# Pacing the row scatters of two halves of a routed feed-forward layer by their own landings

## The chip, the cores and the metric

One Trainium2 chip, one of its cores. The metric is the device time of one execution in microseconds (us). The kernel before takes 638.68 us (median of 3 runs, 638.65 to 639.01).

## The reference

Input x has 8 sequences of 512 tokens of 128 channels, all in float32. The block computes

```python
x = x + 0.5 * ffn(layernorm(x))      # first pass, f = 0
x = x + attn(layernorm(x))           # conv, state-space scan, gate, small MLP
x = x + 0.5 * ffn(layernorm(x))      # second pass, f = 1, same weights

def ffn(x):                          # 8 experts, the best 2 of each token, plus a shared one
    logits = xf @ gate_w + gate_b
    top_w, top_i = top_k(logits, 2); gw = softmax(top_w)
    out = sum over e: combine[:, e] * (gelu(xf @ w1[e] + b1[e]) @ w2[e] + b2[e])
    return out + gelu(xf @ ws1 + bs1) @ ws2 + bs2
```

`attn` contains a scan over time (h = h A' + x B'), done here as a ladder of short matmuls.

## The kernel before, in words

The 4096 tokens are two halves (h = 0, 1) of 2048, and each half goes through each pass (f = 0, 1): four parts (0,0), (0,1), (1,0), (1,1) of the routed work. A part is cut into 23 routed units (`R`, 16 of 256 rows and 7 of 128) and 8 shared units (`S`, 256 tokens). A unit's work is: TensorE (PE) multiplies up (step `UP`, line 1229), ScalarE (ACT) takes the gelu, PE multiplies down (`DN`, line 1244), VectorE (DVE) evacuates PSUM (line 894 for a routed unit into one of four buffers `yo`, NY = 4; line 901 for a shared unit), and for a routed unit GpSimd (POOL) scatters the 128-row blocks of `yo` to their tokens' places in DRAM (`RO`, line 699, `rows_out`, one indirect DMA of 128 rows for each block). DVE may fill a `yo` buffer again only when its last scatter has landed (`s_yo`).

Before a part's routed units can run, its tokens have to be sorted by expert. DVE works out for each token two places (`posI`, line 995), and POOL scatters the normalised tokens `XN` to `xs_dram[h]`, sorted by expert: step `SC`, function `scatter`, line 690. A part has 16 blocks of 128 tokens and two choices, so 32 indirect DMAs of 128 rows of 512 bytes (64 KB) each. They are written in 16 groups (g) of GROUP = 2. Every one raises `s_sc[h]` by 16 when it lands. SyncE's queue (SP) then loads sorted rows into `xin` (`RI`, `rows_in` of SP, line 579); its first load of a part waits for all 32 (`s_sc[h]` at 16 x 32 x the number of parts of this half scattered so far). PE turns them (`X`, line 1211), ACT copies them to `xb`, and `UP` follows. Part (1,1) has no scatter of this kind: its rows are gathered by POOL (`ON_DEMAND`, line 672).

The order of every engine's work is written by hand: `aux_order` gives each step a slot, `main_order` each unit, and `plan` merges them into one list, PLAN, which every engine walks, each taking its own steps in order. `SC` groups stand from slot 20 + 3g/2 for part (0,1), among the units 10 to 21, and from slot 141 + g/2 for part (1,0), among the shared units 64 to 68. `plan` puts `RO` of a unit seven slots behind its `UP`. So POOL's list is, in part (0,1): groups 0 to 6, RO, group 7, RO, groups 8 and 9, RO, group 10, RO, group 11, RO, groups 12 and 13, RO, group 14, RO, group 15, and then the rest of the ROs of part (0,0) (each RO here two indirect DMAs). In part (1,0) the 16 groups stand one behind the other with no RO among them, and the last RO of part (0,1) stands ahead of group 0.

`BESIDE` holds for each `SC` group the unit whose `UP` stands last ahead of it in PLAN. Before each group POOL waits until that unit's first UP bank has been filled by PE (`filled(pool, "UP", BESIDE[...], 0)`). Ahead of group 0 POOL also waits for the zeroed target, the normalised rows, the places and, in the second pass, the last `X` of the first.

Of the kernel before, what the change touches and what calls it, by code (L numbers as in the profile page):

```python
# [24 lines left out]
HALF_S = HALF_T * SUB  # L25
# [243 lines left out]
BESIDE, begun = {}, None  # L269
# [30 lines left out]
def macaron_kernel(nc, x, w1_w, w1_b, v1_w, v1_b, w2_w, w2_b, conv_w, A, Bm, Cm, ln1_g, ln1_b, ln2_g, ln2_b,  # L300
# [29 lines left out]
    with ExitStack() as ctx:  # L330
# [3 lines left out]
        def sem(name):  # L334
            return ctx.enter_context(nc.semaphore(name))
# [99 lines left out]
        s_sc = [sem(f"half{h}_scattered") for h in range(2)]  # L435
# [27 lines left out]
        def filled(eng, *key):  # L463

            b, n = FILL[key]
            eng.wait_ge(s_zfull[b], n + 1)
# [34 lines left out]
        def scatters(f, h):  # L501

            return sum((g, h) not in ON_DEMAND for g in range(f + 1))
# [122 lines left out]
        def _(pool):  # L626
# [49 lines left out]
            def scatter(f, h, g):  # L676

                if g == 0:
                    pool.wait_ge(s_zf[h], 16)
                    pool.wait_ge(s_nm, NB * f + HALF_T * (h + 1))  # L680
                    if BY_DVE["NM"]:
                        pool.wait_ge(s_nmv, NB * f + HALF_T * (h + 1))
                    pool.wait_ge(s_pos, 2 * f + h + 1)
                    if f:
                        filled(pool, "X", PART_OF[0, h][-1].m, 0)
                if BESIDE["SC", f, h, g] is not None:
                    filled(pool, "UP", BESIDE["SC", f, h, g], 0)
                for n in range(GROUP * g, GROUP * (g + 1)):
                    i, k = n // 2, n % 2
                    pool.indirect_dma_start(xs_dram[h][:, :], bass.IndirectOffsetOnAxis(posI[:, h, k, i:i + 1], 0),  # L690
                                            XN[:, HALF_S * h + i, :], None).then_inc(s_sc[h], 16)

# [10 lines left out]
            for name, *key in PLAN:  # L703
                if name == "RI" and on_demand(UNIT[key[0]]):
                    rows_in(UNIT[key[0]])
                elif name == "SC":
                    scatter(*key)
                elif name == "RO":
                    rows_out(UNIT[key[0]])
# [727 lines left out]
```

## Time and profile before

| | us |
|---|---|
| median of 3 runs | 638.68 |
| lowest, highest | 638.65, 639.01 |
| the profiled execution: device time | 636.11 |
| its span, first to last instruction | 634.3 |
| PE busy | 565.8 (89%) |
| POOL busy | 302.9 (48%) |
| ACT busy | 307.8 (49%) |
| DVE busy | 298.1 (47%) |
| mean granted TensorE clock | 0.947 |

The span in 40 slices of 15.9 us; a digit is the busy share of the slice in tenths, PEclk the granted clock of TensorE in tenths of full speed (2.4 GHz; 5 is 1.2 GHz), DMA the mean busy share of the core's 16 DMA engines:

```profile
PE   5797989998999998999698697999999689999990
POOL 3167758777732323411103782133133477777760
PEclk9598989999999999999959898999999899999996
DMA  8971164343556222200130213223142143644416
```

The scatters of part (0,0) are slices 3 to 5, those of (0,1) slices 6 to 10, those of (1,0) slices 22 to 25. A low digit of an engine costs nothing as such; what counts is who waited for whom, which the chain of waits and the timelines tell. All times below are counted from the start of the span.

### The profile page before, as it was taken

The numbers are of one execution on the slowest core, as the hardware profiler recorded it, in microseconds if no ns is written. First come the engines' busy times: TensorE is split into PE (matmuls) and PEld (weight loads), VectorE is DVE, ScalarE is ACT, GpSimd is POOL, SyncE is SP. The second block draws the span as 40 slices with busy tenths as digits, with TensorE's granted clock in tenths as the row PEclk, the third lists the DMA queues.
The fourth block names the chain that finished last, engine by engine and source line by source line (L and its number), as shares of the span: only waits on it lengthen the run. The fifth ranks groups of instructions, "written<-read, shape, count | busy, mean of one in ns | idle before, by whom it ended". The sixth has DMA issues, their size and how long they took to land.

```text
span 634.3 us, 12788 instructions
## 1 busy us (share of the span) xinstructions
PE 565.8 (89%) x3751; PEld 495.5 (78%) x3751; DVE 298.1 (47%) x1002; ACT 307.8 (49%) x779; POOL 302.9 (48%) x323
## 2 busy tenths in 40 slices
PE   5797989998999998999698697999999689999990
PEld 5686979997998777787586475688799589999990
DVE  5496436103139632374688972264445821232115
ACT  3154445555657963245246662336464255555450
POOL 3167758777732323411103782133133477777760
PEclk9598989999999999999959898999999899999996
DMA  8971164343556222200130213223142143644416
GB/s 281 372 219 52 55 196 156 118 152 126 196 172 191 72 75 71 101 31 13 54 89 25 81 42 121 100 76 104 51 133 101 51 150 108 213 142 144 137 52 194
DMA packets 75190, 76.38 MB, mean 120 GB/s; under 512 B 9426, under 2 KB 56644, under 8 KB 75124
## 3 DMA queue, kind: packets, MB, share of 16 engines
q1 hardware_dynamic: 65452, 56.45, 27.4%
q0 software_dynamic: 9312, 19.09, 9.2%
q8 instruction: 33, 0.54, 0.4%
q14 instruction: 33, 0.27, 0.1%
q10 hardware_dynamic: 360, 0.03, 0.0%
HBM read 26.64 MB, written 24.77 MB: 81 GB/s over the span
## 4 chain that ended last, share of the span: by engine, by line
PE 56%; POOL 19%; issue 9%; DVE 8%; DMA 5%; ACT 1%; DVEq 0%; SPq 0%; POOLq 0%; ACTq 0%
PE Z L1229 19%; PE Z L1244 18%; POOL sorted_x_dram L690 13%; POOL token_y_dram L699 5%; PE Z L1259 3%; PE Z L1404 3%; PE Z L1211 2%; PE Z L1393 2%; PE Z L1252 2%; PE Z L1359 2%; PE Z L1379 1%; POOL xin L672 1%; DMA xin<-normed_x_dram,fromI 1%; PE Z L1340 1%; DMA G<-token_y_dram 1%
## 5 line engine op out<-in xcount | busy, mean ns | idle before, releaser
L699 POOL DMA_INDIRECT token_y_dram<-yo,destI x156 | 156.2, 1001 | 206.2 <-DVE yo L894 169.9
L742 ACT ACTIVATE hf<-Z,colv 128x256 f32<-128x256 f32 (+1 forms) x496 | 189.3, 449 | 92.5 <-PE Z L1229 89.7
L1244 PEld LDWEIGHTS Z<-W,hf 128*128 128x128 f32 x1760 | 212.2, 193 | 13.4 <-issue 10.2
L1244 PE MATMUL Z<-W,hf 128*128 (+1 forms) x1760 | 218.8, 277 | 2.6 <-DVE yo L894 1.9
L1229 PE MATMUL Z<-xb,w1r 128*128 128x256 f32 (+1 forms) x736 | 154.6, 354 | 2.0 <-DVE yo L894 2.0
L690 POOL DMA_INDIRECT sorted_x_dram<-XN,posI x96 | 101.8, 1061 | 68.1 <-DVE posI L995 39.2
L1229 PEld LDWEIGHTS Z<-xb,w1r 128*128 128x128 f32 x736 | 123.0, 196 | 13.5 <-DVE yo L894 1.8
L894 DVE TENSOR_TENSOR yo<-Z,b2bc 128x256 f32<-128x256 f32 (+1 forms) x92 | 35.1, 383 | 187.8 <-PE Z L1244 131.8
L726 ACT ACTIVATE xb<-Z 128x256 f32<-128x256 f32 (+1 forms) x92 | 32.1, 350 | 123.1 <-PE Z L1211 121.9
L1229 PE MATMUL Z<-xfT,W 128*128 128x256 f32 x256 | 65.3, 404 | 3.1 <-DVE x_tok L901 3.1
L1229 PEld LDWEIGHTS Z<-xfT,W 128*128 128x128 f32 x256 | 50.2, 204 | 11.4 <-issue 5.0
L672 POOL DMA_INDIRECT xin<-normed_x_dram,fromI x39 | 37.5, 961 | 15.7 <-issue 14.5
L750 ACT ACTIVATE XN<-x_tok,nmr,rst 128x128 f32<-128x128 f32 x64 | 26.8, 486 | 30.1 <-DVE nmr L927 30.1
L1211 PE MATMUL Z<-ident,xin 128*128 128x128 f32 x156 | 33.7, 287 | 7.7 <-DMA xin<-sorted_x_dram 5.1
L1079 DVE SCALAR_TENSOR_TENSOR x_tok<-G,wab,x_tok 128x128 f32<-128x128 f32 x128 | 36.1, 347 | 5.7 <-DMA G<-token_y_dram 5.1
L901 DVE SCALAR_TENSOR_TENSOR x_tok<-Z,x_tok 128x256 f32<-128x256 f32 x32 | 13.4, 421 | 42.8 <-PE Z L1244 42.8
L1211 PEld LDWEIGHTS Z<-ident,xin 128*128 128x128 f32 x156 | 20.6, 148 | 14.1 <-DMA xin<-sorted_x_dram 6.4
L1252 PE MATMUL Z<-ident,XN 128*128 128x128 f32 x96 | 18.2, 325 | 13.5 <-ACT XN L750 13.3
L1252 PEld LDWEIGHTS Z<-ident,XN 128*128 128x128 f32 x96 | 13.5, 169 | 18.9 <-ACT XN L750 15.6
L1165 DVE TENSOR_TENSOR Vt<-Vt,Z 128x62 f32<-128x62 f32 (+11 forms) x26 | 10.3, 396 | 28.7 <-PE Z L1359 28.7
L1100 DVE BATCH_NORM_STATS2 stats<-x_tok 128x6 f32<-128x128 f32 x96 | 20.5, 279 | 5.4 <-DMA x_tok<-in_L_attn_x_dram 5.2
L1259 PEld LDWEIGHTS Z<-gw,xfT 128*128 128x128 f32 x128 | 22.1, 263 | 0.1
(191 smaller groups left out, 499.4 us busy)
## 6 DMA issues: line engine op xcount, KB each, us to landing
w1r<-W SPq DMA_DIRECT2D x92, 256.0 KB, 2.4
G<-token_y_dram SPq DMA_DIRECT2D x32, 256.0 KB, 3.7
xin<-sorted_x_dram SPq DMA_DIRECT2D x48, 128.0 KB
sorted_x_dram<-gel SPq DMA_DIRECT2D x2, 2496.0 KB, 12.8
W<-in_L_ffn_w_dram SPq DMA_DIRECT2D x16, 256.0 KB
token_y_dram<-yo,destI POOLq DMA_INDIRECT x156
x_tok<-in_L_attn_x_dram SPq DMA_DIRECT2D x8, 256.0 KB, 5.6
out_dram<-x_tok SPq DMA_DIRECT2D x8, 256.0 KB
```

The source lines that it names most:

```text
L672: pool.indirect_dma_start(xin[:, u.r % NI, s, :], None, xn_dram[u.h][:, :], bass.IndirectOffsetOnAxis(fromI[:, u.h, u.block + s:u.block + ...
L690: pool.indirect_dma_start(xs_dram[h][:, :], bass.IndirectOffsetOnAxis(posI[:, h, k, i:i + 1], 0), XN[:, HALF_S * h + i, :], None).then_inc ...
L699: pool.indirect_dma_start(yt_dram[u.h][:, :], bass.IndirectOffsetOnAxis(destI[:, u.h, u.block + s:u.block + s + 1], 0), yo[:, u.r % NY, s, ...
L726: nc.scalar.activation(xb[:, u.r % NXB, 0:u.w], bank("X", u.m, 0)[:, 0:u.w], ACT.Copy).then_inc(free("X", u.m, 0), 1)
L742: ins = nc.scalar.activation(hf[:, u.m % NH, c, 0:u.w], bank("UP", u.m, c // 2)[:, o:o + u.w], ACT.Gelu, bias=bias)
L894: TT(yo[:, u.r % NY, 0:u.nb], y, b2bc[:, bass.ds(e, 1), :].to_broadcast([P, u.nb, D]), ALU.add).then_inc(free("DN", u.m, 0), 1)
L1079: ins = STT(x_tok[:, i, :], G[:, j % 2, c, s, :], wab[:, c, i:i + 1], x_tok[:, i, :], ALU.mult, ALU.add)
L1211: ins = TR(bank("X", u.m, 0)[:, s * P:(s + 1) * P], xin[:, u.r % NI, s, :], ident[:])
L1229: ins = MM(bank("UP", u.m, c // 2)[:, o:o + u.w], w[:, c * P:(c + 1) * P], xt, start=True, stop=True)
L1244: ins = MM(bank("DN", u.m, 0)[:, s * P:(s + 1) * P], hf[:, u.m % NH, c, s * P:(s + 1) * P], W[:, e, 1, c * P:(c + 1) * P], start=c == 0, s ...
L1252: ins = TR(bank(name, *key, 0)[:, s * P:(s + 1) * P], src(s), ident[:])
L1259: ins = MM(bank("GT", f, h, 0)[:, s * E:(s + 1) * E], xfT[:, i * P:(i + 1) * P], gw[:], start=True, stop=True)
```

## The change

In parts (0,1) and (1,0) the wait on PE's unit ahead of each scatter group is left out. In its place POOL waits, ahead of the scatters n = 4, 8, ... 28 of the part (n counts the 32 indirect DMAs), until the semaphore of the half has counted all n scatters so far: seven waits in each of the two parts. `scatters(f, h) - 1` is 0 for (0,1) and 1 for (1,0), as half 0 has been scattered once before. Part (0,0) keeps its waits. The number, the order and the contents of the DMAs stay as they are.

```diff
--- before.py
+++ after.py
@@ -683,10 +683,12 @@
                     pool.wait_ge(s_pos, 2 * f + h + 1)
                     if f:
                         filled(pool, "X", PART_OF[0, h][-1].m, 0)
-                if BESIDE["SC", f, h, g] is not None:
+                if (f, h) not in ((0, 1), (1, 0)) and BESIDE["SC", f, h, g] is not None:
                     filled(pool, "UP", BESIDE["SC", f, h, g], 0)
                 for n in range(GROUP * g, GROUP * (g + 1)):
                     i, k = n // 2, n % 2
+                    if (f, h) in ((0, 1), (1, 0)) and n % 4 == 0 and n:
+                        pool.wait_ge(s_sc[h], 16 * (2 * HALF_S * (scatters(f, h) - 1) + n))
                     pool.indirect_dma_start(xs_dram[h][:, :], bass.IndirectOffsetOnAxis(posI[:, h, k, i:i + 1], 0),
                                             XN[:, HALF_S * h + i, :], None).then_inc(s_sc[h], 16)
```

## Rows read from the trace of the kernel before

**Rows 1.** The page: shares of the chain that ended last, by engine, by line.

```profile
PE 56%; POOL 19%; issue 9%; DVE 8%; DMA 5%; ACT 1%; DVEq 0%; SPq 0%; POOLq 0%; ACTq 0%
```

**Rows 2.** Chain that ended last, part (0,1): start us, length us, what.

```profile
112.79 0.96 POOL sorted_x_dram L690
...
149.40 2.23 DMA token_y_dram<-yo,destI
...
156.47 0.44 DVE yo L894
157.04 1.13 PE Z L1229 x8
```

**Rows 3.** The same chain, part (1,0).

```profile
340.89 0.96 POOL sorted_x_dram L690
...
384.66 2.23 DMA sorted_x_dram<-XN,posI
386.91 2.11 DMA xin<-sorted_x_dram
389.06 0.44 PE Z L1211 x2
```

**Rows 4.** Timeline of POOL, part (0,1): start us, length us, line, operation [idle before <-releaser].

```profile
83.41 0.95 POOL L690 DMA_INDIRECT sorted_x_dram<-XN,posI  x1 [4.14 <-DVE posI L995]
84.67 0.96 POOL L690 DMA_INDIRECT sorted_x_dram<-XN,posI  x1 [0.31 <-issue]
...
94.07 1.07 POOL L690 DMA_INDIRECT sorted_x_dram<-XN,posI  x1 [0.86 <-PE Z L1229]
...
101.75 1.72 POOL L699 DMA_INDIRECT token_y_dram<-yo,destI  x1 [0.31 <-issue]
...
110.26 0.96 POOL L699 DMA_INDIRECT token_y_dram<-yo,destI  x1 [0.30 <-issue]
...
144.36 0.96 POOL L690 DMA_INDIRECT sorted_x_dram<-XN,posI  x1 [0.30 <-issue]
...
178.17 0.95 POOL L699 DMA_INDIRECT token_y_dram<-yo,destI  x1 [2.11 <-DVE yo L894]
```

**Rows 5.** The scatter line in the window 340 to 390: count, durations, landing.

```profile
L690 POOL DMA_INDIRECT sorted_x_dram<-XN,posI x32: 954/958/1971, 340.9 to 384.7; - x32
...
DMA to landing us min/median/max: 2.2/2.5/3.6
```

**Rows 6.** Timeline of PE: its waits around the two parts.

```profile
144.88 2.05 PE L1244 MATMUL Z<-W,hf 128*128 x16 [0.65 <-DVE yo L894]
...
149.72 1.13 PE L1229 MATMUL Z<-xb,w1r 128*128 128x256 f32 x4 [1.39 <-DVE yo L894]
...
157.04 1.13 PE L1229 MATMUL Z<-xb,w1r 128*128 128x128 f32 x8 [0.61 <-DVE yo L894]
...
389.06 0.90 PE L1211 MATMUL Z<-ident,xin 128*128 128x128 f32 x4 [2.27 <-DMA xin<-sorted_x_dram]
```

**Rows 7.** Timeline of DVE: work beside slow scatters, and evacuations behind a scatter's landing.

```profile
104.50 4.62 DVE L1016 TENSOR_TENSOR gel<-row_no,at_row 128x1024 bf16<-128x1024 f32 x4
...
149.24 0.42 DVE L894 TENSOR_TENSOR yo<-Z,b2bc 128x256 f32<-128x256 f32 x1 [4.63 <-DMA token_y_dram<-yo,destI]
...
177.60 0.29 DVE L894 TENSOR_TENSOR yo<-Z,b2bc 128x128 f32<-128x128 f32 x1 [2.77 <-PE Z L1244]
```

**Rows 8.** Busy time by stretch: stretch, length, PE, PEld, DVE, ACT, POOL, granted clock, DMA, GB/s.

```profile
311.00:317.00 6.00, 0.67 (x6) 0.48 (x5) 4.78 (x24) 0.67 (x2) 0.96 (x1) 0.82 0.42 121
...
323.00:328.00 5.00, 5.00 (x26) 5.00 (x24) 4.27 (x27) 0.60 (x1) 0.00 (x0) 0.50 0.56 166
...
389.00:391.00 2.00, 1.92 (x9) 1.52 (x10) 0.39 (x1) 0.78 (x3) 0.00 (x0) 0.72 0.82 238
391.00:394.00 3.00, 3.00 (x10) 2.32 (x9) 0.00 (x0) 1.21 (x3) 0.00 (x0) 0.62 0.48 156
```

**Rows 9.** Timeline of SP's queue: the 24th load of sorted rows, the first of (0,1).

```profile
151.57 0.54 SPq L579 DMA_DIRECT2D xin<-sorted_x_dram  x1
```

## The prediction

> **What bounds the kernel now.** I read the shares of the chain of waits first: PE carries 56% of it and POOL 19% [rows 1]. So a change of POOL's pace costs nothing in most stretches and its full length in some, and the question is whether the two changed parts lie in those. The chain in order of time answers it. In part (0,1) it leaves PE for POOL at 112.79 and stays there, instruction behind instruction, scatters and ROs mixed, until the RO at 149.40; its landing frees a `yo` buffer, DVE evacuates, and PE goes on at 157.04 [rows 2]. In part (1,0) the chain is on POOL from the first scatter at 340.89 to the last at 384.66, whose landing after 2.23 us starts the load of sorted rows, which takes 2.11 us more; PE continues at 389.06 [rows 3]. PE's own timeline says the same: three short waits of 0.65, 1.39 and 0.61 us behind evacuations in (0,1), and one of 2.27 us for sorted rows in (1,0) [rows 6]. PE is thus just out of work when POOL delivers, in both places. Then the timeline of POOL: start to start a scatter takes 1.26 us (83.41 to 84.67), of which 0.96 is busy and 0.30 a fixed gap that is there whether or not a wait stands ahead [rows 4]. From 83.41 to past 173 POOL has no other pause than one of 0.86 us at 94.07.
>
> **What the removed waits cost.** In (0,1) exactly one of the 16 waits on PE bound: the pause of 0.86 us at 94.07, released by PE, less the usual gap of 0.30, is 0.56 us [rows 4]. In (1,0) none did: 32 scatters from 340.89 to 384.66 with a pause of 0.30 us each (the chain shows nothing else there) [rows 3]. So the removal is worth at most 0.56 us.
>
> **What an added wait costs.** The wait ahead of scatter n asks for the landing of n - 1, which was issued just before it where no RO stands between. A scatter lands 2.2 us after its start at least, 2.5 in the median, 3.6 at most [rows 5]; the last one of (1,0), with nothing behind it, took 2.23 [rows 3]. POOL resumes 0.28 us after its releaser: the evacuation of 177.60 ends at 177.89, the RO starts at 178.17 [rows 4, 7]. Start to start is then 2.23 + 0.28 = 2.51 us in place of 1.26, a cost of 1.25 a wait. With the median landing it is 2.5 + 0.28 - 1.26 = 1.52, with the longest 2.62, and with 2.2 and no time to resume 0.94. In all but the slowest cases nothing else is queued at the fourth scatter, like the last one of (1,0); so I take 1.3. The ends of the range are 0.94 and 2.62.
>
> **How many of the 14 waits are exposed.** In (1,0) no RO stands between the groups, so all seven are: 7 x 1.3 = 9.1 us. In (0,1) the waits ahead of groups 2, 4 and 6 have only scatters ahead of them and are exposed: 3 x 1.3 = 3.9 us. The waits ahead of groups 8, 10, 12 and 14 each have a pair of ROs directly ahead of them. From the start of the scatter that they wait for, POOL has three instructions of its own to issue, 3 x 1.26 = 3.78 us, more than 2.51 or even 2.78; only the longest landing, 3.6 + 0.28 = 3.88, would show, by 0.1. I take 0 for these four; if that cover were gone (an RO that itself waits) they would cost up to 1.3 each, 5 in all. The first two exposed waits also pass the point where the PE wait of 0.56 us had bound, since group 4 then starts about 2 us later than 94.07, when that unit has begun; so the 0.56 is gained. (0,1): 3.9 - 0.6 = 3.3 us on POOL.
>
> **What the pauses save.** Some scatters are slow: from 101.75 to 110.26 four instructions take 8.51 us, 3.5 more than 4 x 1.26 [rows 4]; from 340.89 to 384.66 31 steps take 43.77, 4.7 more than 31 x 1.26 [rows 3]. The longest of them lie beside DVE's four operations of L1016 [rows 7]. That DVE work does not wait for the scatters, so it stays where it is in time, and a pause of POOL that falls into it replaces part of a slow instruction. Pauses are 1.3 of each 6.3 us, a fifth, so a fifth of 4.7 is 0.9 and at most one pause can fall into the 3.5 of (0,1). I take half of that, 0.4 and 0.2: a pause that ends with a slow landing saves nothing. The Trainium skill (SBUF — State Buffer, "Who interferes with whom") says that copies and tensor-scalar operations of VectorE can lock the port pair that GpSimd's descriptor writing needs, and that a tensor-tensor operation has no such two-port mode and takes only the read side; L1016 is a tensor-tensor operation, and POOL is slow beside it all the same, so the trace does not bear the rule out as it stands. By the rule the slowness would have another source that moves along with the scatters, nothing would be saved, and the sum below would be 0.6 higher.
>
> **Does the delay reach the end?** In (1,0), 9.1 - 0.4 = 8.7 us on POOL: PE already stands idle for 2.27 us when the rows come [rows 6], all that is behind it on PE (turning, up, the scan ladder) waits in order, and SP's loads too; nothing is left to do meanwhile. Full length: 8.7. In (0,1), 3.3 - 0.2 = 3.1 us: queued behind the waiting scatters on POOL are the ROs of part (0,0), their landings free `yo`, and DVE's evacuation at 149.24 had waited 4.63 us for such a landing [rows 7]. PE has already used up the PSUM banks that cover this, as its waits from 144.88 on show [rows 6]; every gate up to 157.04 shifts by 3.1, and afterwards PE runs in order, nearly without waits, to the next stage. The other reader of these scatters is SP: the last is issued at 144.36 [rows 4] and lands by about 147, while SP comes to the first load of part (0,1) only at 151.57 [rows 9], 4.7 us later; 3.1 fits into that, and ACT's overwriting of `XN` (NR) comes later still. So 3.1.
>
> Sum: 8.7 + 3.1 = 11.8 us. The profiled execution took 636.11 (span 634.3, 1.8 around it) and would take 647.9; the median of the runs is 2.57 above it, so the forecast is 638.68 + 11.8 = **650.5 us**, 1.8% slower.
>
> **TensorE's clock.** PE's wait before 389.06 grows from 2.27 to about 11 us. Already now the granted clock behind it is 0.72 from 389 to 391 and 0.62 from 391 to 394 [rows 8], a mix of the levels 1.2 and 2.4 GHz, so the loss of one restart (2 x 0.28 + 3 x 0.38 = 1.7 us) is already in the time before. I take 0 for the difference. The trace has a longer loss too: after 311 to 317, when PE was busy for 0.67 of 6 us, the clock was still 0.50 from 323 to 328 [rows 8]. The Trainium skill (TensorE: Matmul & The Clock Gate, "What's actually happening") has the idle state as the lower of two levels, which activity releases; by that a longer idle time falls no lower and costs no more than one restart, and the sum stays.
>
> **Rivals.**
> 1. The (0,1) delay is hidden: PE and DVE make up 3.1 us between 145 and 175, because PE's waits there are short. For it: evacuations go on waiting for landings later without PE waiting. Against: PE's waits from 144.88 on are released by exactly these. Then only (1,0) counts: 638.68 + 8.7 = 647.4. Chance 0.13.
> 2. Slower still: the clock stays at the lower level after the 11 us of idling as it did until 328, say 7 us longer than now, at half a microsecond lost for each: + 3.5; or a landing with resumption takes 2.9 in place of 2.56, 10 x 0.34 = 3.4. Either gives 654. Chance 0.17.
> 3. Faster than before: the slow scatters are slow because too many are in flight. With four at most all of the 3.5 + 4.7 = 8.2 us extra would go, and 0.56 with it, 8.7 in all. It decides only if a wait costs less than 8.7 / 10 = 0.87 us, that is a landing and resumption under 2.13, below the least landing of all (2.2) [rows 5]. If four at a time land in 1.96, 10 x 0.7 - 8.7 = -1.7, 637.0. Against it: the spacing is 1.26 and the landing 2.5, so just two are in flight now; there is no crowd to disperse. Chance 0.03.
> 4. The change doesn't do what it says: the counts are reached when POOL comes to the wait, for instance if landings were counted early, or the waits had a wrong base. The bases are right (0 for (0,1), 512 for (1,0)), so 0.03, with 638.1 to 638.7.
>
> **How the numbers follow.** My forecast, both parts at full length and 1.1 to 1.6 us a wait, has 0.64: 10 x 1.1 - 1.2 = 9.8 to 10 x 1.6 - 1.2 = 14.8, that is 648.5 to 653.5. Adding rival 1 below (647.4, or 646.4 with the cheapest waits) and most of rival 2 above gives 646.4 to 655.5; all seven waits at the longest landing is not taken in. A measurement of this kernel can tell about 0.2% (1.3 us) from no change. Slower by more than that: 0.64 + 0.13 + 0.17 = 0.94; faster 0.02 of rival 3; the rest, 0.04, within.
>
> **What would show it.** On POOL in (1,0): seven pauses of about 1.6 us (0.3 + 1.3) ahead of every fourth scatter, released by the scatters' own landing; last scatter about 393 + 3. In (0,1): three such pauses before 103 and none ahead of groups 8, 10, 12, 14; the pause of 0.86 us released by PE gone; the first RO near 105. PE's waits between 140 and 158 grow from 2.65 to 5 or 6 us in sum; its wait for sorted rows in (1,0) grows by 8 to 9. DVE's L1016 keeps its place relative to PE. The forecast is wrong if pauses are under 1 us, if the four covered waits show, if PE at 175 is less than 3 us late, or if the granted clock behind the long wait stays low beyond 5 us.

## The result and the profile after

The changed kernel takes 648.32 us (median of 10 runs, 647.31 to 652.58), the kernel before 637.45 (10 runs beside them, the three of the start among them). The ratio, which is what the comparison is judged by, is 1.0183, 95% interval 1.0153 to 1.0213: 11.7 us slower (9.8 to 13.6), where the prediction said 11.8. The two medians alone are 10.9 us apart. The forecast of 650.5 us was counted from 638.68, the median of the first three runs. The profiled execution took 648.75 us with a span of 647.0, 12.7 us more than the span before. The shares of the chain of waits first, then the chain at the end of part (1,0):

```profile
PE 56%; POOL 14%; DVE 12%; DMA 9%; issue 7%; ACT 1%; DVEq 0%; SPq 0%; POOLq 0%; ACTq 0%
```

```profile
390.77 2.23 DMA sorted_x_dram<-XN,posI
393.00 0.27 issue
393.27 0.96 POOL sorted_x_dram L692
...
397.06 2.23 DMA sorted_x_dram<-XN,posI
...
399.31 2.12 DMA xin<-sorted_x_dram
...
401.47 1.15 PE Z L1213 x4
```

POOL's share of the chain has fallen from 19% [rows 1] to 14% and DMA's has risen from 5 to 9: every fourth scatter the chain now passes through its landing, 2.23 us, and 0.27 until POOL starts again. Start to start that is 2.5 in place of 1.26 us. POOL's timeline in both parts (columns as in [rows 4]):

```profile
82.25 0.95 POOL L692 DMA_INDIRECT sorted_x_dram<-XN,posI  x1 [2.05 <-DVE posI L997]
...
88.80 0.96 POOL L692 DMA_INDIRECT sorted_x_dram<-XN,posI  x1 [1.81 <-DMA sorted_x_dram<-XN,posI]
...
95.12 1.11 POOL L692 DMA_INDIRECT sorted_x_dram<-XN,posI  x1 [1.58 <-DMA sorted_x_dram<-XN,posI]
...
101.55 0.96 POOL L692 DMA_INDIRECT sorted_x_dram<-XN,posI  x1 [1.54 <-DMA sorted_x_dram<-XN,posI]
...
140.20 0.95 POOL L692 DMA_INDIRECT sorted_x_dram<-XN,posI  x1 [0.48 <-DMA sorted_x_dram<-XN,posI]
...
146.50 0.96 POOL L692 DMA_INDIRECT sorted_x_dram<-XN,posI  x1 [0.30 <-issue]
...
343.50 1.01 POOL L692 DMA_INDIRECT sorted_x_dram<-XN,posI  x1 [29.33 <-DVE posI L997]
...
350.06 0.95 POOL L692 DMA_INDIRECT sorted_x_dram<-XN,posI  x1 [1.69 <-DMA sorted_x_dram<-XN,posI]
...
363.39 2.23 POOL L692 DMA_INDIRECT sorted_x_dram<-XN,posI  x1 [1.54 <-DMA sorted_x_dram<-XN,posI]
365.92 1.65 POOL L692 DMA_INDIRECT sorted_x_dram<-XN,posI  x1 [0.30 <-issue]
367.87 1.97 POOL L692 DMA_INDIRECT sorted_x_dram<-XN,posI  x1 [0.30 <-issue]
370.14 1.96 POOL L692 DMA_INDIRECT sorted_x_dram<-XN,posI  x1 [0.30 <-issue]
...
397.06 0.96 POOL L692 DMA_INDIRECT sorted_x_dram<-XN,posI  x1 [0.30 <-issue]
```

Three pauses before 103 in (0,1), one of 0.48 at a wait with ROs ahead of it and none at the other three of these, seven in (1,0); the pause of 0.86 us released by PE [rows 4] is gone. From the first scatter to the last, (0,1) took 60.95 us (83.41 to 144.36) and takes 64.25, + 3.30; (1,0) took 43.77 (340.89 to 384.66) and takes 53.56, + 9.79. PE's timeline at the places of [rows 6], and the stretches that answer to [rows 8]:

```profile
83.80 1.71 PE L1213 MATMUL Z<-ident,xin 128*128 128x128 f32 x6 [4.69 <-DMA xin<-sorted_x_dram]
147.02 2.05 PE L1246 MATMUL Z<-W,hf 128*128 x16 [0.70 <-DVE yo L896]
151.87 1.13 PE L1231 MATMUL Z<-xb,w1r 128*128 128x256 f32 x4 [1.40 <-DVE yo L896]
159.21 1.13 PE L1231 MATMUL Z<-xb,w1r 128*128 128x128 f32 x8 [0.62 <-DVE yo L896]
...
401.47 1.15 PE L1213 MATMUL Z<-ident,xin 128*128 128x128 f32 x4 [11.90 <-DMA xin<-sorted_x_dram]
...
406.71 0.40 PE L1361 MATMUL Z<-Vt,pwT 128*128 128x64 f32 x2
```

```profile
401.00:403.00 2.00, 1.53 (x7) 1.33 (x8) 0.00 (x0) 0.66 (x2) 0.00 (x0) 0.50 0.90 248
403.00:406.00 3.00, 3.00 (x10) 2.43 (x9) 0.39 (x1) 1.14 (x4) 0.00 (x0) 0.50 0.49 153
406.00:409.00 3.00, 2.29 (x12) 1.75 (x11) 0.74 (x3) 1.02 (x3) 0.00 (x0) 0.88 0.52 167
```

PE's wait for the sorted rows of (1,0) grew from 2.27 to 11.90 us. In the trace of before the operation that answers to 406.71 is this one:

```profile
393.71 0.38 PE L1359 MATMUL Z<-Vt,pwT 128*128 128x64 f32 x2
```

The account of the 12.7 us of span: 2.61 are there when the scatters of (1,0) start (343.50 against 340.89), 9.79 are added while they are issued, and 0.3 come after. The 0.3 is a net sum: PE was 12.41 us late at the sorted rows (401.47 against 389.06) and 13.00 at 406.71, so the slower restart of TensorE's clock cost 0.6 (0.50 until 406 and 0.88 to 409, where it was 0.72 and 0.62 until 394 before), and 0.3 of it came back in part (1,1). Of the 2.61, about 1.0 was there before the first added wait (88.80): PE resumed at 83.80 in this execution and at 82.78 in that of before. So this one pair of traces does not give the price of part (0,1); e1 below does. PE's three waits between 140 and 160 did not grow, 2.72 us in sum against 2.65; what that means is taken up below.

### The profile page after: what moved, and what is told of

It is laid out like the page before. It is cut to its first block, busy times and chain, and to the rows that moved or that the text cites. A ratio compares the mean times of both kernels' runs of the same rounds, so it can differ in the third digit from the quotient of the medians.

```text
span 647.0 us, 12787 instructions
## 1 busy us (share of the span) xinstructions
PE 567.9 (88%) x3751; PEld 496.5 (77%) x3751; DVE 299.4 (46%) x1002; ACT 308.3 (48%) x779; POOL 303.7 (47%) x323
## 4 chain that ended last, share of the span: by engine, by line
PE 56%; POOL 14%; DVE 12%; DMA 9%; issue 7%; ACT 1%; DVEq 0%; SPq 0%; POOLq 0%; ACTq 0%
PE Z L1231 19%; PE Z L1246 18%; POOL sorted_x_dram L692 9%; DMA sorted_x_dram<-XN,posI 5%; POOL token_y_dram L701 4%; PE Z L1261 3%; PE Z L1406 2%; PE Z L1254 2%; PE Z L1395 2%; PE Z L1213 2%; PE Z L1361 2%; DVE gel L1018 1%; PE Z L1381 1%; POOL xin L672 1%; PE Z L1342 1%
## 5 line engine op out<-in xcount | busy, mean ns | idle before, releaser
L1231 PE MATMUL Z<-xfT,W 128*128 128x256 f32 x256 | 67.2, 413 | 3.5 <-DVE x_tok L903 3.5
L1231 PEld LDWEIGHTS Z<-xfT,W 128*128 128x128 f32 x256 | 51.5, 210 | 12.4 <-issue 5.4
L1254 PE MATMUL Z<-ident,XN 128*128 128x128 f32 x96 | 18.2, 324 | 11.8 <-ACT XN L752 11.7
```

Source lines behind the costliest of these rows:

```text
L1231: ins = MM(bank("UP", u.m, c // 2)[:, o:o + u.w], w[:, c * P:(c + 1) * P], xt, start=True, stop=True)
L1254: ins = TR(bank(name, *key, 0)[:, s * P:(s + 1) * P], src(s), ident[:])
```

## The experiments

My theory: the time is the number of exposed waits times what a landing lasts beyond the usual step, in both parts, as POOL sets the pace of both. Rivals: (0,1) is hidden; the removed waits on PE were what protected other transfers; the slow scatters change with the pacing. The us below are the ratio less 1, times the median of the kernel before in the same comparison (636.35 to 638.0).

**e1: the change in part (0,1) alone.**

```diff
-                if (f, h) not in ((0, 1), (1, 0)) and BESIDE["SC", f, h, g] is not None:
+                if (f, h) != (0, 1) and BESIDE["SC", f, h, g] is not None:
...
-                    if (f, h) in ((0, 1), (1, 0)) and n % 4 == 0 and n:
+                    if (f, h) == (0, 1) and n % 4 == 0 and n:
```

> The change in part (0,1) alone; part (1,0) keeps the waits on PE. My theory: its three exposed pauses cost 1.24 to 1.5 us each on POOL, which sets the pace there, and the 0.56 us wait on PE goes: 3 to 3.5 us slower than before, +0.5%. Rival (PE and DVE make the delay up by 175): within 0.7 us of before.

Ratio 1.0036 (1.0008 to 1.0064): 2.3 us slower, between 0.5 and 4.1. The theory's 3 to 3.5 lies inside; of the rival's range up to 0.7 only the edge does. POOL's stretch was 64.27 us (81.69 to 145.96), like that of the full change.

**e2: the change in part (1,0) alone.**

```diff
-                if (f, h) not in ((0, 1), (1, 0)) and BESIDE["SC", f, h, g] is not None:
+                if (f, h) != (1, 0) and BESIDE["SC", f, h, g] is not None:
...
-                    if (f, h) in ((0, 1), (1, 0)) and n % 4 == 0 and n:
+                    if (f, h) == (1, 0) and n % 4 == 0 and n:
```

> The change in part (1,0) alone; part (0,1) keeps the waits on PE. My theory: seven exposed pauses of 1.24 us each over the usual gap, 8.8 us, and slow scatters that move by up to 1 us: 8.5 to 10 us slower than before, +1.4%. Rival (the delay in (0,1) is hidden, so that this part is the whole effect): 11.5 to 12.5 us.

Ratio 1.0135 (1.0098 to 1.0171): 8.6 us slower (6.2 to 10.9), the stretch 53.55 us, + 9.8. With the 2.3 us above that is 10.9 of the 11.7 us, so the parts add within the intervals, and the rival's 11.5 to 12.5 for this part alone falls. This kernel keeps the waits on PE in (0,1), and its timeline of POOL there was not that of [rows 4]:

```profile
91.83 0.96 POOL L692 DMA_INDIRECT sorted_x_dram<-XN,posI  x1 [0.99 <-PE Z L1231]
...
95.56 1.07 POOL L692 DMA_INDIRECT sorted_x_dram<-XN,posI  x1 [1.52 <-PE Z L1231]
```

Two waits on PE bound, 0.99 + 1.52 less twice 0.30: 1.91 us in place of 0.56. The stretches of time go with it, first those of before, then those of e2 (columns as in [rows 8]):

```profile
85.00:87.00 2.00, 2.00 (x8) 1.68 (x7) 0.00 (x0) 0.65 (x3) 1.58 (x2) 0.72 0.79 249
87.00:89.00 2.00, 2.00 (x19) 1.98 (x19) 0.00 (x0) 1.15 (x3) 1.50 (x2) 1.00 0.82 252
```

```profile
83.00:85.00 2.00, 2.00 (x8) 1.41 (x9) 0.03 (x1) 1.07 (x3) 1.12 (x2) 0.50 0.69 196
...
87.00:89.00 2.00, 2.00 (x9) 1.80 (x8) 0.00 (x0) 1.15 (x3) 1.39 (x3) 0.50 0.76 234
```

In this execution TensorE's clock stayed at its lower level until 89 after PE's wait for the rows of (0,0); in the profile of before it was 0.72 from 85 to 87 and full from 87. PE's first `UP` took 3.62 us in place of 2.69 and its second began at 90.52 in place of 89.03, and POOL, tied to them, waited longer. The run e6 below, whose code is the same up to there, stands between the two: 3.06 us for the first `UP`, and 0.87 of waiting beyond the usual gap.

**e3: no waits at all in the two parts, neither on PE nor on landings** (against the changed kernel).

```diff
-                    if (f, h) in ((0, 1), (1, 0)) and n % 4 == 0 and n:
-                        pool.wait_ge(s_sc[h], 16 * (2 * HALF_S * (scatters(f, h) - 1) + n))
```

> Both parts without the waits on PE and without waits on landings: POOL issues its list as fast as it can. My theory: 0.56 us less on POOL in (0,1) and nothing in (1,0), so 0 to 0.6 us faster than before, which this measurement can hardly tell from no change. Rival (the waits on PE hold back scatters that crowd other transfers, and their removal is what costs): 3 us or more slower, with no pause on POOL.

Ratio 0.9970 (0.9950 to 0.9991): 1.9 us faster (0.6 to 3.2). The rival (crowding) would have made it 3 us slower and falls. My 0 to 0.6 was too small: the wait on PE cost 0.56, 0.87 and 1.91 us in the traces of before, e6 and e2. POOL's stretch in (0,1) was 59.62 us, 1.33 less than in the profile of before and 2.66 less than in that of e2; in (1,0) 43.80, as before, so nothing is gained there.

**e5: a wait ahead of every second scatter.**

```diff
-                    if (f, h) in ((0, 1), (1, 0)) and n % 4 == 0 and n:
+                    if (f, h) in ((0, 1), (1, 0)) and n % 2 == 0 and n:
```

> As the changed kernel, with the wait ahead of every second scatter in place of every fourth. Exposed waits: 15 in (1,0), and in (0,1) those ahead of groups 1 to 6, 9 and 13, eight. My theory, linear in exposed waits at 1.24 us: 23 x 1.24 = 28.5, less 0.6, about 28 us slower than before (16 more than the changed kernel). If the landing grew shorter with fewer in flight, or if part of it were absorbed, less than 22.

Ratio 1.0433 (1.0394 to 1.0471): 27.6 us slower (25.1 to 30.0), where 28 had been expected. The scatters' line in (1,0):

```profile
L692 POOL DMA_INDIRECT sorted_x_dram<-XN,posI x32: 952/958/2232, 351.9 to 414.1; - x32
...
  DMA sorted_x_dram<-XN,posI: 23.6, 15
```

15 pauses of 23.6 us, less 15 x 0.30, are 19.1, or 1.27 each; the stretch was 62.24, 18.5 longer than before. 15 exposed waits for 7 cost 18.5 us for 9.8, and two in flight land no sooner than four. In (0,1) the eight exposed waits were dearer, 15.8 us of pauses or 1.68 each above the gap (the longest pause 3.23), and yet the stretch grew by 10.55 us only: two pauses fell beside DVE's L1012 to L1018 (103.55 to 111.5), and what the POOL instructions of this part held above their usual 0.957 fell from 3.6 us to 1.2. So 27.6 for 28 is linear in sum, by two departures that nearly cancel in (0,1).

**e12: only the waits that ROs cover.**

```diff
-                    if (f, h) in ((0, 1), (1, 0)) and n % 4 == 0 and n:
+                    if (f, h) == (0, 1) and n % 4 == 0 and n >= 16:
```

> No waits on PE in parts (0,1) and (1,0), as in e3_no_waits; of the waits on landings only the four stay that have a pair of ROs directly ahead of them, those ahead of scatters 16, 20, 24 and 28 of part (0,1). My theory (3.78 us of POOL's own work cover a landing of 2.2 to 3.6 us): pauses of 0.2 us over the gap at most once, and the time of e3_no_waits, 0.3% faster than before. Rival (a wait costs POOL something even when it is met, or the landings behind ROs are longer): four waits at 1.24 us, 0.3% or more slower than before.

Ratio 0.9986 (0.9962 to 1.0010), that is 0.9 us less than before (2.4 less to 0.6 more); e3's 1.9 lies inside, the rival's slower by 0.3% does not. POOL had no pause at any of the four waits, and its stretch was 59.94 us (83.59 to 143.53) against 59.62. A wait that is met costs nothing that these runs can show.

**The slow scatters.** In the profile after, four long scatters stand at 363.39 to 370.14, and (1,0) holds 5.68 us above 32 x 0.957 where it held 4.68 before. The pauses had not saved 0.4 us; the scatters were slower by 1.0. DVE's operations beside them are L1012 to L1018 (363.33 to 371.3), here those of after:

```profile
363.33 1.45 DVE L1012 TENSOR_TENSOR ids<-blk_no,at_blk 128x1248 bf16<-128x1248 f32 x1
...
365.28 1.45 DVE L1015 TENSOR_TENSOR ids<-ids,slot_no 128x1248 bf16<-128x1248 bf16 x1
366.65 4.63 DVE L1018 TENSOR_TENSOR gel<-row_no,at_row 128x1024 bf16<-128x1024 f32 x4
```

The first test of that link, e6, made DVE do L1016 of part (1,0) twice, in the kernel before (L1016, L1018 after the change, compares row numbers to build 0/1 matrices, the one-hots):

```diff
+                if (f, h) == (1, 0):
+                    for c in range(4):
+                        k, i = c // 2, c % 2 * (HALF_S // 2)
+                        count(TT(is_row[:, k, i:i + HALF_S // 2, :], row_no[:].unsqueeze(1).to_broadcast([P, HALF_S // 2, P]),
+                                 at_row[:, k, i:i + HALF_S // 2].unsqueeze(2).to_broadcast([P, HALF_S // 2, P]), ALU.is_equal))
+                    dve.wait_ge(s_chain, chain[0])
```

> The kernel before, in which DVE makes the four one-hot operations of L1016 of part (1,0) twice (4.6 us of DVE work more, same output). Theory (a POOL instruction beside one of these operations is held up): three to four scatters more take 1.97 in place of 0.96 us, the 31 steps of (1,0) take 47 to 47.8 us in place of 43.8, and the time is 3 to 4 us longer. Rival (another source of the slow scatters, which moves along with them): the 31 steps stay at 43.8 us.

Ratio 0.9997 (0.9964 to 1.0029). The stretch was 44.89 us, 1.1 more, not 3 to 4: beside the 4.6 us of added DVE work one more scatter took 1.97 us, and another took 0.95:

```profile
366.34 1.96 POOL L690 DMA_INDIRECT sorted_x_dram<-XN,posI  x1 [0.30 <-issue]
368.61 0.95 POOL L690 DMA_INDIRECT sorted_x_dram<-XN,posI  x1 [0.31 <-issue]
369.87 1.97 POOL L690 DMA_INDIRECT sorted_x_dram<-XN,posI  x1 [0.30 <-issue]
```

So the size that I had expected was wrong, and so was the picture that everything beside L1016 is slow. The second test, e7, in all four parts, changed the form of the operation: 32 of 128 elements with one tensor operand and a scalar per partition, for 4 of 1024 with two.

```diff
                 for c in range(4):
-                    k, i = c // 2, c % 2 * (HALF_S // 2)
-                    TT(is_row[:, k, i:i + HALF_S // 2, :], row_no[:].unsqueeze(1).to_broadcast([P, HALF_S // 2, P]),
-                       at_row[:, k, i:i + HALF_S // 2].unsqueeze(2).to_broadcast([P, HALF_S // 2, P]), ALU.is_equal
-                       ).then_inc(s_hot, 1)
+                    for i in range(8 * c, 8 * (c + 1)):
+                        ins = TS(is_row[:, i // HALF_S, i % HALF_S, :], row_no[:],
+                                 at_row[:, i // HALF_S, i % HALF_S:i % HALF_S + 1], None, ALU.is_equal)
+                    ins.then_inc(s_hot, 1)
```

> The kernel before, in which the four one-hot operations with two operands in SBUF (L1016, in three parts) are 32 operations with one tensor operand and a scalar per partition, 128 elements each, same output. If the hold-up belongs to operations with two SBUF operands: the instructions of 1.64 to 1.97 us on POOL beside them go back to 0.96 to 1.1, 3 us less in each of the three parts, 6 to 9 us faster in all. If it belongs to any DVE work of that length: no less than now, within 1.5 us of before. If it is worse with the other form: slower.

Ratio 0.9919 (0.9892 to 0.9947): 5.2 us faster (3.4 to 6.9), where 6 to 9 had been expected. DVE's line and POOL's beside it in part (1,0):

```profile
359.55 6.41 DVE L1016 TENSOR_SCALAR gel<-row_no,at_row 128x128 bf16<-128x128 f32 x32
```

```profile
358.82 1.64 POOL L690 DMA_INDIRECT sorted_x_dram<-XN,posI  x1 [0.30 <-issue]
360.77 1.07 POOL L690 DMA_INDIRECT sorted_x_dram<-XN,posI  x1 [0.30 <-issue]
...
363.40 1.08 POOL L690 DMA_INDIRECT sorted_x_dram<-XN,posI  x1 [0.30 <-issue]
```

DVE is busy longer, 6.41 against 4.62 us, and yet no scatter beside it takes more than 1.08. The long scatters that remain (1.60 and 1.64 at 356.92 and 358.82) stand beside the two operations of 1.45 us that kept two tensor operands. The three stretches fell from 42.27, 60.95 and 43.77 to 40.60, 59.22 and 42.02, 5.15 us in all. That this is also what the kernel gained is in part chance: 0.56 of it is the pause behind PE, which did not occur in this execution, and in part (1,1), where PE waits for the one-hots themselves, the longer work of DVE cost, 5.93 us of PE's waits for L1016 in place of 4.43.

So the hold-up does not hang on how long DVE is busy. The edit changed two things about an operation, though: one tensor operand for two, and about 0.2 us for 1.16. Shorter operations with two operands in SBUF were not tried. The trace of before has an answer to half of that: L1165, L1173 and L1193 are tensor-tensor operations of up to 0.69 us with one of the two operands in PSUM, and each of the 16 indirect DMAs beside them took 0.95 or 0.96 us. One of them, with the two operations of DVE beside it:

```profile
267.85 1.29 DVE L1173 TENSOR_TENSOR gm<-Z,xfT 128x512 f32<-128x512 f32 x2 [0.45 <-PE Z L1368]
```

```profile
267.67 0.96 POOL L699 DMA_INDIRECT token_y_dram<-yo,destI  x1 [0.57 <-DVE yo L894]
```

Beside L1149 to L1159, 0.68 to 0.75 us each with both tensor operands in SBUF, the scatters of the same trace took up to 1.27 and 1.50. So the second operand in SBUF matters at equal length; how much of e7's gain the shorter operations made is open.

**e8: row numbers in bfloat16, on top of this.** The diff is that above and this line:

```diff
-        row_no = sb("row_no", [P, P])
+        row_no = sb("row_no", [P, P], BF16)
```

> As the last one, with the row numbers in bfloat16, so that DVE's 32 operations are shorter. If POOL's hold-up goes by DVE's time in them, it shrinks further or equally; DVE needs 1 to 2 us less for them in each part. 6 to 10 us faster than before under the theory of two SBUF operands; if the faster form of DVE holds POOL up for its length, 2 us or so remain in each part.

Ratio 0.9913 (0.9883 to 0.9943). The 5.5 us gained are just under the 6 to 10 expected. DVE took 5.35 us for the 32 operations in place of 6.41, and POOL's stretches were 40.43, 58.40 and 41.97. The gain over e7 is inside the intervals.

**e9: without the waits on PE in two parts, on top of this.**

```diff
-                if BESIDE["SC", f, h, g] is not None:
+                if (f, h) not in ((0, 1), (1, 0)) and BESIDE["SC", f, h, g] is not None:
```

> The last one with the waits on PE left out in parts (0,1) and (1,0) too, and no waits on landings. The two gains should add, as both are on POOL: the last one's time less 0.5 to 2 us.

Ratio 0.9889 (0.9851 to 0.9926), 7.1 us faster than before (4.7 to 9.5); the median is 628.29 us. The point estimate is 1.5 us below that of e8, as expected, and the intervals overlap.

**e10: block and slot numbers in bfloat16 too.**

```diff
-        at_blk = sb("at_blk", [P, 2, HALF_S])
+        at_blk = sb("at_blk", [P, 2, HALF_S], BF16)
...
-        blk_no = sb("blk_no", [P, BLOCKS])
-        slot_no = sb("slot_no", [P, 2 * HALF_S])
+        blk_no = sb("blk_no", [P, BLOCKS], BF16)
+        slot_no = sb("slot_no", [P, 2 * HALF_S], BF16)
```

> The fastest version so far (one-hots by operations with one tensor operand, row numbers in bfloat16, no waits on PE in two parts) with the block numbers and slot numbers in bfloat16 too, so that the two remaining long operations with two SBUF operands (L1010, L1013, 1.45 us each) may become shorter. If they do, the one or two scatters of 1.5 to 1.7 us left beside them in each part go back to 0.96, 1 to 2 us faster in all, 626 to 627 us; if DVE takes 1.45 us for them still, the same as the version before it, 628.3.

Ratio 0.9883 (0.9851 to 0.9915), the same as e9. DVE takes 1.45 us for each of the two operations still, with bfloat16 operands:

```profile
358.30 1.45 DVE L1010 TENSOR_TENSOR ids<-blk_no,at_blk 128x1248 bf16<-128x1248 bf16 x1
```

**e11: the full change with the new one-hots** (the diffs of e7 and e8 on the changed kernel).

> The changed kernel with the one-hots by operations with one tensor operand (row numbers in bfloat16). The pauses of seven and three waits stay at 1.24 us each over the gap, and the hold-ups beside the one-hots go: 1.83% for the change less 0.87% for the one-hots, +1.0% against before (643 to 644.5). If the pauses and the hold-ups shared their cost, less than +0.6%.

Ratio 1.0150 (1.0110 to 1.0191), 9.6 us slower than before, where + 1.0% had been expected, just outside the interval. The hold-ups beside the one-hots went ((1,0) took 51.14 us in place of 53.56), but (0,1) took 64.94, longer than the 64.25 of the changed kernel. Its three pauses were 2.79, 2.34 and 1.99 us:

```profile
89.29 1.11 POOL L692 DMA_INDIRECT sorted_x_dram<-XN,posI  x1 [2.79 <-DMA sorted_x_dram<-XN,posI]
...
96.55 1.92 POOL L692 DMA_INDIRECT sorted_x_dram<-XN,posI  x1 [2.34 <-DMA sorted_x_dram<-XN,posI]
```

The scatter ahead of 89.29 started at 85.55 and landed about 3.5 us later, while the DMA engines were busy for 0.70 of the time from 85 to 87. Against e8, which differs from it by the waits alone, the change costs 2.4% here, where it cost 1.8% with the old one-hots; the intervals are too wide to call that more. The case that pauses and hold-ups share their cost had asked for less than 0.6% against before, and the interval (from 1.1%) does not reach it. That the long landing came from the busy DMA engines was not tested by itself.

## Why the prediction was right, and where it was not

The whole came out as forecast, 11.7 against 11.8 us, and the waits that bound are those that the prediction named. That the two figures lie 0.1 apart is luck: four of its terms were off, (1,0) came out 1.1 us dearer on POOL than forecast (9.8 for 8.7) and (0,1) cheaper by the point estimate of e1 (2.3 for 3.1), and intervals of 2 us on either side could not have told them apart.

**The exposed waits, right.** Ten of 14 were exposed, at 1.3 us each by the sum. In (1,0) seven pauses of 10.9 us in all, less 7 x 0.30, are 8.8 us, or 1.26 each; in (0,1) (1.81 + 1.58 + 1.54) less 0.9 is 4.0 against 3.9. The price was read from one row, the landing of a scatter with nothing behind it [rows 3], and the 0.28 us of resumption from another engine's release [rows 4, 7]; both held (2.23 and 0.27). The cost went up with their number (e5), at 1.27 each in (1,0).

**The covered waits, right.** I took 0, with 0.1 for the longest landing. One of the four showed 0.18 (0.48 less 0.30): that scatter took 3.70 us to land. e12 shows the four together to cost nothing that can be measured.

**What the removed waits cost, wrong in size.** "So the removal is worth at most 0.56 us" came from one execution. In the trace of e2 the same waits cost 1.91, and removing them gained 1.9 us (e3). A wait on another engine's progress is worth what that engine happens to be late, and in the traces of before, e6 and e2 it went up with the length of PE's first `UP`, 2.69, 3.06 and 3.62 us. A range from 0 to a few us would have been right; the 0.56 is a sample.

**What the pauses save, wrong in sign.** "I take half of that, 0.4 and 0.2": in (1,0) the slow scatters cost 1.0 us more instead (5.68 above the normal busy time against 4.68). I reasoned that a pause of POOL beside a fixed stretch of DVE's work leaves fewer scatters beside it. In the changed kernel a pause ended at 363.39, at the very start of that stretch, and the scatter that then started together with L1012 (363.33, 1.45 us) took 2.23 us, where before the second of the stretch (362.16, beside the same step) took 1.07; the three behind it took 1.65, 1.97 and 1.96 as their like did before. In (0,1) the pauses saved 0.35, more than the 0.2 said, and in e5, with pauses inside the stretch, 2.4. The term has no sign that can be read off beforehand, as it hangs on where pauses lie; it should have been a range around 0.

This also concerns the rule that I weighed. The Trainium skill (SBUF — State Buffer, "Who interferes with whom") says besides what I had cited that a VectorE operation with two SBUF inputs contends with a GpSimd instruction that reads SBUF, and an indirect DMA has its places in SBUF (`posI`); that it is this read which is held up is my inference. I had taken only the half of the rule on descriptor writing. With one tensor input the hold-up beside L1016 went (e7), and with one of two inputs in PSUM there was none (0.95 and 0.96 us beside L1173), which agrees with that sentence; that the rule as cited was contradicted was my misreading. The lock by tensor-scalar operations, which I had cited, did not show beside the 32 of e7 and of e8 (at most 1.08 us); whether they ran in a mode that takes both ports no run tells. e6 does not fit it fully: of the four scatters that started beside eight such operations in a row (364.07 to 369.87), one was not held at all. That stays open.

**Does the delay reach the end: right in (1,0), not as described in (0,1).** In (1,0) PE's wait grew by 9.6 us, all of POOL's 9.8 but 0.2. In (0,1) I had said that PE's waits between 140 and 158 would grow from 2.65 to 5 or 6 us. They stayed at 2.72, and PE was 2.2 us late at the last of them (159.21 against 157.04), less than the 3 at 175 that the prediction had asked for. In that execution PE resumed 1.55 us after POOL's first scatter (83.80 and 82.25) where it had been 0.63 ahead of it (82.78 and 83.41), and its first `UP` ran 3.62 us in place of 2.69 at the lower clock: PE was 3.1 us later against POOL by itself, about as much as POOL had lost, so the two met as before. Had POOL not been late, at most those 2.72 us of waits would have gone. The 3.1 us of my sum assume that PE has the lead of the one trace of before; e1 puts the mean at 2.3 us (0.5 to 4.1). The same lead is why single traces have to be read against POOL's first scatter. Counted from POOL's first scatter to PE's third resumption (157.04, line 1229) the trace of before has 73.6 us, that of e2, with the same code in (0,1), 75.0, the changed kernel 77.0, e1 77.0, e3 72.3 and e12 72.6.

**The clock, near.** I took 0 for the longer idling; the restart cost 0.6 us more by 406.71. From PE's resumption at 401.47 the clock was at its lower level for about 5.2 us (0.50 to 406, then 0.88 over 3 us), at the very edge of the 5 us that the prediction had named as a sign of being wrong. Rival 2 (a clock that stays down for 7 us longer, or dearer landings) did not come, nor did rival 1, since the parts add (e1, e2). The idea of rival 3, that scatters are slow because too many are in flight, is refuted: with two at a time (e5) the landing in (1,0) is as long as with four, and 4.1 us of hold-ups stay there; they shrink when DVE's form changes (e7). Rival 4 is refuted by the seven pauses.

## What to carry to other kernels

Where the issuing engine itself sets the pace, pacing its DMAs by their own landings costs the full landing less one step for every wait, unless other work of that engine stands between: put the wait behind such work, where it is free, or leave it out. A wait on another engine costs what that engine is late, and that varies from execution to execution; read more than one trace, or give it a range. And when an engine is the bottleneck by issuing indirect DMAs, look at what VectorE does beside the longest of them: here, the form of one VectorE step, done in all four parts, was worth 5 us, while no pacing by landings that was tried gained anything beyond its interval.

## What the runs showed that I had not expected

Indirect DMAs on POOL of 0.96 us took mostly 1.6 to 2.0 us beside VectorE operations of 1.16 and 1.45 us with two tensor operands in SBUF, 0.95 or 0.96 beside tensor-tensor operations of up to 0.69 us with one operand in PSUM, and at most 1.08 beside 32 short operations with one tensor operand and a scalar, though these kept VectorE busy for 6.41 us in place of 4.62. With the new form and without the waits on PE the kernel takes 628.29 us, ratio 0.9889 (0.9851 to 0.9926), faster than the kernel before and the changed one. And the time that TensorE's clock needs to come back after the same wait for sorted rows differed between executions of the same code up to there: full from 87 in one, at the lower level until 89 in another.
